# Attention rounds of a fused tower: the middle cast on GpSimd, value blocks in pairs, products for the maxima dealt anew, the late maxima at step 4

## The chip, the cores and the metric

The kernel runs on one core of a Trainium2 chip. The metric is the device time of one execution in microseconds (us), and lower is better. The core has five engines with a queue each: TensorE (PE: matmuls and transpositions), VectorE (DVE), ScalarE (ACT), GpSimd (POOL) and SyncE (SP, which only issues DMAs here). They wait for each other by semaphores alone.

## What is computed

Sixteen sequences of 512 tokens go through a small tower: embedding rows with a memory matrix ("trace"), then attention with twelve heads of 16, then a feed-forward part with GELU. The change lies in the attention, in which the keys serve as the values too:

```python
def _L0_attn_ref(x, w_qkv, w_out):
    scale = W ** (-0.5)
    qkv = x @ w_qkv
    q, k, v = jnp.split(qkv, 3, axis=2)
    attn_score = jnp.einsum('binh,bjnh->bijn', q, k) * scale
    attn_weight = jax.nn.softmax(attn_score, axis=2)
    out = jnp.einsum('bijn,bjnh->binh', attn_weight, k)
    return out.reshape(B, S, W) @ w_out

h = _L0_tok_ref(x, ...)
h = h + _L0_attn_ref(_layernorm(h), L0_attn_w_qkv, L0_attn_w_out)
h = h + _L0_ffn_ref(_layernorm(h), ...)
```

## The kernel before

The program has three phases: the tokens (to about 110 us), attention (to about 1015 us) and the feed-forward part. Attention works on one sequence of 512 tokens (a batch) in a round of 24 steps (`STEPS`). In round b the engines hold several batches at once: the scores, the exponentials and the values of batch b; the maxima of the scores of batch b + 1, which must be known before its exponentials; and the hidden rows, norms and projections ("front") of batch b + 2, with the rest of the output of batch b - 1. The rounds stand one after another: round -1 (no scores yet), 0 and 1, a loop over 2 to 11, then 12 to 15. Rounds 14 and 15 have no front part, and round 15 has no maxima to prepare. Buffers alternate with the parity of b, which is why the same work reads `wide` in one round and `q_even,k_even` in the next.

What PE does in a step is written out by hand in `sequence` of `attention_tensor`:

- `scores` (L1106): two matmuls of 512 columns, and ACT takes their exponentials (`exp`, L861).
- `max_products`: a product for the maxima (L1088, one matmul of 512 columns into bank 4 or 5 of PSUM), of which there are 48 in a round. DVE reduces each (`maxima`, L962). The product after next goes into the same bank, and so waits until this one is reduced. `MAX_AT` says how many there are in each of five places of each step: after the scores (0), after each of the two value blocks (1 and 2), between the halves of a hidden, projection or output tile (3), and at the step's end (4).
- `values` (L1119): at steps 6, 10, 14, 18 and 22, and at step 1 for the batch before, two blocks (i = 0, 1), each of four matmuls on a quarter of the array's columns, counted as eight by the profile.
- one further piece: hidden tiles `h0_tiles` (L1052, steps 1 and 2), `k_transpose` (L1080, 3 and 4), `z_transpose` (L1063, 5 and 6), `project` (L1072, 8, 10 and 11), `o_transpose` (L1127), `a_transpose` (L1133), `out_tiles` (L1140), and `max_transpose` (L1095), early (eight heads, step 17) and late (the last four heads, step 0 of the next round). They all write bank 7 of PSUM (`mb`) one after another, so each waits until ACT or DVE has emptied it.

The projected queries and keys `x` are split into three bf16 parts whose sum is the float32 value. ACT rounds `part[0]` (L836). POOL subtracts it from `x` and keeps `rest` (L772). DVE rounds `part[1]` from `rest` (`middle`, L958, steps 12, 13 and 14), and POOL subtracts again for `part[2]` (L776). SP stores the three parts and loads them into stacks (L669, L680), from which the next round's products and scores read. DVE splits the maxima themselves as well (`split_max`, L970 to L973), early ones at step 16 and late ones after the round's last product. After the transposition ACT copies them (`m_copy`, L848), and SP loads them as two more rows of the queries (`load_max`, L688).

## Time and profile before

| | |
|---|---|
| median of 3 runs | 1281.4 us (1280.87 to 1281.66) |
| the profiled execution, its own time | 1280.39 us |
| its span, first to last instruction | 1278.7 us |
| PE busy | 1143.1 us, 89% of the span |
| DVE busy | 902.6 us, 71% |
| ACT busy | 721.9 us, 56% |
| POOL busy | 402.5 us, 31% |
| mean granted TensorE clock | 0.961 of full speed |

A row of a timeline gives the start of a piece of work, its length, the engine, the line and operation, what it writes and reads, how many instructions were merged, and in brackets the idle time of the engine ahead of it with what ended it. PE's matmuls overlap: the next starts before the modelled end of the last, so distances from start to start tell the pace, and the idle time in brackets is smaller than the delay.

### The profile page before, as it was taken

To read this page: it belongs to the slowest core of one execution; us is meant where nothing else is said; L and a number is where in the kernel's file an instruction comes from. 1 tells how busy PE (TensorE), PEld (TensorE's weight loads), DVE (VectorE), ACT (ScalarE), POOL (GpSimd) and SP (SyncE) were. 2 spreads that over 40 slices of the span, in tenths; PEclk is the share of its full clock that TensorE was granted. 3 is DMA by queue.
4 is the path that set the end of the run, shared out by engine and by line. 5 is a ranking of instruction groups with operands and counts; after the bars stand their busy time and mean duration, and the time that the engine had idled before them with its cause. 6 is when DMAs were issued, how large, how long until landed. Compare 5 with 4: busy or idle time off the path is not lost.

```text
span 1278.7 us, 21429 instructions
## 1 busy us (share of the span) xinstructions
PE 1143.1 (89%) x6372; PEld 649.5 (51%) x6372; DVE 902.6 (71%) x2032; ACT 721.9 (56%) x991; POOL 402.5 (31%) x407
## 2 busy tenths in 40 slices
PE   1984679999999999999999999999998879999998
PEld 0883414334444444444444444444432359998898
DVE  4887587787787777877778787787774255666553
ACT  0761306666666666666666666666665655445552
POOL 7754351120120201202012021120201148767774
PEclk8998768999999999999999999999998979999999
DMA  6217450313334143251342314313212022222311
GB/s 186 78 53 233 103 146 26 118 45 125 95 72 122 53 105 103 70 124 53 95 111 62 124 62 86 117 57 113 83 43 82 13 87 75 74 74 79 98 57 37
DMA packets 95424, 113.12 MB, mean 88 GB/s; under 512 B 14289, under 2 KB 82608, under 8 KB 95376
## 3 DMA queue, kind: packets, MB, share of 16 engines
q1 hardware_dynamic: 91408, 103.08, 27.9%
q0 software_dynamic: 3968, 9.44, 2.7%
q8 instruction: 24, 0.39, 0.1%
q14 instruction: 24, 0.20, 0.1%
HBM read 66.07 MB, written 44.04 MB: 86 GB/s over the span
## 4 chain that ended last, share of the span: by engine, by line
PE 43%; issue 32%; DVE 9%; POOL 5%; ACT 2%; DMA 0%; POOLq 0%; DVEq 0%; SPq 0%; ACTq 0%
PE ps L1428 8%; PE ps L1119 7%; PE ps L1438 6%; PE ps L1088 6%; PE ps L1072 4%; PE ps L1106 4%; POOL part L776 3%; PE ps L1440 3%; DVE mx L962 3%; POOL rstd L764 2%; DVE part L958 1%; PE ps L1063 1%; PE ps L636 1%; PE ps L1140 1%; DVE zc L952 1%
## 5 line engine op out<-in xcount | busy, mean ns | idle before, releaser
L962 DVE TENSOR_REDUCE mx<-ps 128x1 f32<-128x512 f32 x768 | 515.8, 689 | 157.6 <-PE ps L1088 152.1
L861 ACT ACTIVATE wide<-ps 128x1024 f32<-128x1024 f32 x384 | 380.3, 1023 | 60.4 <-PE ps L1106 58.8
L1119 PE MATMUL ps<-wide,kaug 128*32 128x512 f32 x1536 | 204.4, 608 | 1.1 <-ACT wide L861 1.1
L1088 PE MATMUL ps<-k_even,q_even 96*128 96x512 bf16 x384 | 154.6, 405 | 11.5 <-DVE mx L962 10.4
L1088 PE MATMUL ps<-wide 96*128 96x512 bf16 x384 | 148.1, 387 | 8.5 <-DVE mx L962 7.1
L764 POOL TENSOR_TENSOR rstd<-ve,half 128x2 f32<-128x2 f32 x32 | 24.8, 776 | 365.1 <-DVE ve L937 365.1
L772 POOL TENSOR_TENSOR rest<-x,part 128x512 f32<-128x512 f32 x48 | 55.7, 1161 | 241.6 <-ACT part L836 241.6
L1327 POOL TENSOR_TENSOR act_lo<-wide,act_hi 128x512 fp32r<-128x512 f32 x96 | 121.9, 1302 | 4.4 <-ACT act_hi L1361 4.4
L1428 PE MATMUL ps<-zc,w0c 128*128 128x512 f32 x480 | 121.2, 405 | 2.0 <-DVE zc L650 2.0
L1358 ACT ACTIVATE wide<-ps,b 128x512 f32<-128x512 f32 x96 | 66.8, 696 | 99.1 <-PE ps L1428 99.1
L1106 PE MATMUL ps<-wide 98*128 98x512 bf16 x384 | 114.4, 381 | 2.9 <-ACT wide L861 2.9
L1106 PE MATMUL ps<-q_even,k_even 98*128 98x512 bf16 x384 | 115.7, 382 | 0.0
L1438 PE MATMUL ps<-w1c,act_hi 128*128 128x384 f32 x384 | 111.0, 360 | 0.0
L1088 PEld LDWEIGHTS ps<-k_even,q_even 96*128 96x128 bf16 x384 | 37.2, 97 | 143.0 <-DVE mx L962 109.0
L1088 PEld LDWEIGHTS ps<-wide 96*128 96x128 bf16 x384 | 36.9, 96 | 138.2 <-DVE mx L962 103.6
L1428 PEld LDWEIGHTS ps<-zc,w0c 128*128 128x128 f32 x480 | 89.9, 192 | 22.1 <-issue 2.3
L1440 PE MATMUL ps<-w1c,act_lo 128*128 128x192 f32 x384 | 96.2, 251 | 0.0
L1072 PE MATMUL ps<-zc,wqk_c 128*128 128x512 f32 x240 | 83.7, 472 | 4.1 <-DVE zc L952 2.8
L1440 PEld LDWEIGHTS ps<-w1c,act_lo 128*128 128x128 f32 x384 | 73.3, 191 | 0.7
L650 DVE TENSOR_TENSOR zc<-ps,zc 128x512 fp32r<-128x512 f32 (+1 forms) x32 | 22.0, 688 | 71.5 <-ACT zc L644 71.0
L1438 PEld LDWEIGHTS ps<-w1c,act_hi 128*128 128x128 f32 x384 | 72.1, 188 | 0.7
L776 POOL TENSOR_TENSOR part<-rest,part 128x512 bf16<-128x512 f32 x48 | 56.0, 1171 | 39.4 <-DVE part L958 39.4
(149 smaller groups left out, 1599.3 us busy)
## 6 DMA issues: line engine op xcount, KB each, us to landing
parts_d<-part SPq DMA_DIRECT2D x48, 384.0 KB, 2.6
wide<-parts_d SPq DMA_DIRECT2D x288, 64.0 KB, 2.5
q_even<-parts_d SPq DMA_DIRECT2D x144, 64.0 KB, 2.9
k_even<-parts_d SPq DMA_DIRECT2D x144, 64.0 KB, 3.0
h_d<-h SPq DMA_DIRECT2D x16, 384.0 KB, 2.4
y_d<-z_or_y SPq DMA_DIRECT2D x16, 384.0 KB, 2.8
lnxb<-lnx_d SPq DMA_DIRECT2D x15, 383.2 KB, 3.9
lnx_d<-wide POOLq DMA_DIRECT2D x8, 384.0 KB, 11.0
```

What stands on the lines that cost most here:

```text
L776: pool.tensor_tensor(part[2][:, c, :], rest[:, c, :], part[1][:, c, :], ALU.subtract).then_inc(p_lo, 1)
L861: act.activation(E[:, u % 2, s % 4, :, :], ps[:, 2 * (s % 2):2 * (s % 2) + 2, :], ACT.Exp, scale=SCALE).then_inc(a_exp, 1)
L962: dve.tensor_reduce(mx[:, k % NT, k // NT:k // NT + 1], ps[:, 4 + k % 2, :], AX_X, ALU.max, negate=True).then_inc(v_mx, 1)
L1072: last = pe.matmul(ps[:, bank, :], wqk_c[:, w, c * P:(c + 1) * P], zc0[:, z_part, :], start=(j == 0), stop=(j == len(USES) - 1))
L1088: pe.matmul(ps[:, 4 + k % 2, :], qs[par][0:ST, h, t * P:(t + 1) * P], ks[par][0:ST, h, :], start=True, stop=True).then_inc(t_mx, 1)
L1106: last = pe.matmul(ps[:, 2 * (s % 2) + i, :], ks[par][0:ROWS, h, t * P:(t + 1) * P], qs[par][0:ROWS, h, :], start=True, stop=True)
L1119: last = pe.matmul(ps[32 * j:32 * j + 32, 6, :], kaug[par][:, t, 4 * (u // 2) + j, :], E[:, u % 2, j, i, :], start=(t == 0), stop=(t == NT ...
L1327: pool.tensor_tensor(act_lo[k][:, m, :], act_s[k][:, m, :], act_hi[k][:, m, :].bitcast(F32), ALU.subtract).then_inc(f_lo, 1)
L1358: act.activation(act_s[k][:, m, :], bank, ACT.Gelu_apprx_tanh, bias=b0[:, m:m + 1]).then_inc(f_act, 1)
L1428: last = pe.matmul(ps[:, (2 * k + m) % 4, :], w0c[:, w, m * P:(m + 1) * P], zc[k][:, z_part, :], start=(j == 0), stop=(j == len(USES) - 1))
L1438: pe.matmul(bank, act_hi[k][:, m, t * P:(t + 1) * P], w1c[:, m, :, :].rearrange("p a e -> p (a e)"), start=(m == 0), stop=False)
L1440: last = pe.matmul(bank[:, 0:D], act_lo[k][:, m, t * P:(t + 1) * P], w1c[:, m, 0, :], start=False, stop=(m == HC - 1))
```

## The change

The middle part is rounded by POOL: in `split`, right behind each subtraction for `rest`, a `tensor_copy` makes `part[1]`, and the semaphore `p_mid` takes the place of `v_mid`; `middle` and its calls are gone from DVE. Both value blocks of a step now stand together, and the products of places 1 and 2 come behind them. `MAX_AT` is a table written by hand. The hidden tiles, the key transpositions and the norms' statistics move one step ahead (hidden tiles at 0 and 1, keys at 2 and 3), and the late maxima are transposed at step 4 of the next round rather than at step 0. On SP `load_max` of the late maxima stands behind `store_h0` and `load_x`. The table `MAX_AT` is shown by two of its lines:

```diff
-LATE_MAX_AT = 0
-H0_AT = (1, 2)
-KEYS_AT = (3, 4)
+LATE_MAX_AT = 4
+H0_AT = (0, 1)
+KEYS_AT = (2, 3)
-MIDDLE_AT = (12, 13, 14)
-MAX_AT = [(1, int(s in VALUES_AT + (LAST_VALUES_AT,)), int(s in VALUES_AT + (LAST_VALUES_AT,)),
-           int(s in H0_AT + PROJECT_AT + OUT_AT), int(s in PROJECT_AT + (PROJECT_AT[2] + 1, SUMS_AT[1] - 2))) for s in range(STEPS)]
+MAX_AT = [(1, 0, 0, 0, 1), (1, 0, 0, 2, 0), (0, 0, 0, 0, 0), (1, 0, 0, 0, 1),
+          (1, 0, 0, 0, 0), (1, 0, 0, 0, 0), (2, 2, 0, 0, 0), (1, 0, 0, 0, 0),
...
-                sp.wait_ge((a_hi, v_mid, p_lo)[r], 3 * (n + 1))
+                sp.wait_ge((a_hi, p_mid, p_lo)[r], 3 * (n + 1))
...
             def sequence(b, par, ahead=True, first=False, front=True, last=False):
-                load_max(b, par, 1)
                 if front:
                     store_h0(b + 2)
                 if ahead:
                     load_x(b + 3)
+                load_max(b, par, 1)
...
                 for c in range(3):
                     pool.wait_ge(a_hi, 3 * n + c + 1)
-                    wait(pool, v_mid, 3 * n)
+                    wait(pool, p_lo, 3 * n)
                     pool.tensor_tensor(rest[:, c, :], x[:, c, :], part[0][:, c, :], ALU.subtract).then_inc(p_rest, 1)
+                    wait_apart(pool, p_rest, 3 * n + c + 1, passed)
+                    wait_apart(pool, d_pt[1], 16 * n, passed)
+                    pool.tensor_copy(part[1][:, c, :], rest[:, c, :]).then_inc(p_mid, 1)
                 for c in range(3):
-                    pool.wait_ge(v_mid, 3 * n + c + 1)
+                    pool.wait_ge(p_mid, 3 * n + c + 1)
...
-            def middle(n, c):
-                dve.wait_ge(p_rest, 3 * n + c + 1)
-                wait(dve, d_pt[1], 16 * n)
-                dve.tensor_copy(part[1][:, c, :], rest[:, c, :]).then_inc(v_mid, 1)
...
                                 normalise(b + 2, 0)
+                            if s == H0_AT[1] + 2 and front:
                                 normalise(b + 2, 1)
...
                             values(b - 1, 1 - par, 5, i)
-                        max_products(1 + i)
-                    if s == LATE_MAX_AT and main:
-                        if first:
-                            pe.wait_ge(a_m, 2 * b + 1)
-                        else:
-                            pe.wait_ge(v_nm, 3 * b - 1)
-                        max_transpose(b, 1)
+                    for place in (1, 2):
+                        max_products(place)
...
                     if s in NORM_AT and front:
-                        if s == NORM_AT[0]:
+                        if s == NORM_AT[0] and main:
+                            pe.wait_ge(a_m, 2 * b + 2)
+                        elif s == NORM_AT[0]:
                             pe.wait_ge(a_kt, 2 * (b + 1) + 2)
...
+                    if s == LATE_MAX_AT and main:
+                        if not last:
+                            pe.wait_ge(a_kt, 2 * (b + 1) + 2)
+                        else:
+                            pe.wait_ge(v_nm, 3 * b - 1)
+                        max_transpose(b, 1)
```

The new lines stand a few numbers lower or higher than the old ones: scores L1104, products L1086, values L1117, hidden tiles L1050, keys L1078, norms L1061, late maxima L1093; on DVE the reductions L963, on POOL the subtractions L775 and L782 and the new cast L778.

PE at the head of round 12 (steps 0 and 1, with the late maxima's transposition `mparts` and the value blocks of the batch before), first as it was:

```order
L1106 MATMUL ps<-q_even,k_even 128x512 x2
L1088 MATMUL ps<-wide 128x512
L1095 MATMUL ps<-ident,mparts 8x128 x4
L1106 MATMUL ps<-q_even,k_even 128x512 x2
L1088 MATMUL ps<-wide 128x512
L1119 MATMUL ps<-wide,kaug 32x512 x4
L1088 MATMUL ps<-wide 128x512
L1119 MATMUL ps<-wide,kaug 32x512 x4
L1088 MATMUL ps<-wide 128x512
L1052 MATMUL ps<-M,lnxb 128x192 x2
```

and the same head now:

```order
L1104 MATMUL ps<-q_even,k_even 128x512 x2
L1086 MATMUL ps<-wide 128x512
L1050 MATMUL ps<-M,lnxb 128x192 x4
L1086 MATMUL ps<-wide 128x512
L1104 MATMUL ps<-q_even,k_even 128x512 x2
L1086 MATMUL ps<-wide 128x512
L1117 MATMUL ps<-wide,kaug 32x512 x8
L1050 MATMUL ps<-M,lnxb 128x192 x2
L1086 MATMUL ps<-wide 128x512 x2
```

The transposition of `mparts` is gone from step 0, a hidden tile stands in its place, and the eight value matmuls of step 1 stand without a product among them.

PE in steps 4 to 6 of the same round, where the second key transposition (`x`) and the normed rows (`z_or_y`) are transposed, as it was:

```order
L1080 MATMUL ps<-ident,x 128x128 x4
L1106 MATMUL ps<-q_even,k_even 128x512 x2
L1088 MATMUL ps<-wide 128x512
L1063 MATMUL ps<-ident,z_or_y 128x128 x4
L1106 MATMUL ps<-q_even,k_even 128x512 x2
L1088 MATMUL ps<-wide 128x512
L1119 MATMUL ps<-wide,kaug 32x512 x4
L1088 MATMUL ps<-wide 128x512
L1119 MATMUL ps<-wide,kaug 32x512 x4
```

and now:

```order
L1093 MATMUL ps<-ident,mparts 8x128 x4
L1104 MATMUL ps<-q_even,k_even 128x512 x2
L1086 MATMUL ps<-wide 128x512
L1061 MATMUL ps<-ident,z_or_y 128x128 x4
L1104 MATMUL ps<-q_even,k_even 128x512 x2
L1086 MATMUL ps<-wide 128x512 x2
L1117 MATMUL ps<-wide,kaug 32x512 x8
L1086 MATMUL ps<-wide 128x512 x2
```

The late maxima now stand between the keys and the normed rows, and two products come ahead of the value blocks and two behind them.

DVE between the second low part of the norm (`zc` of 64 rows, step 6) and the split of the early maxima (step 16), as it was:

```order
L962 TENSOR_REDUCE mx<-ps 128x1 x9
L958 CAST part<-rest 128x512
L962 TENSOR_REDUCE mx<-ps 128x1 x2
L958 CAST part<-rest 128x512
L980 RECIPROCAL recip<-ps 128x16
L983 TENSOR_TENSOR at<-ps,recip 128x4x64
L962 TENSOR_REDUCE mx<-ps 128x1 x3
L958 CAST part<-rest 128x512
L962 TENSOR_REDUCE mx<-ps 128x1
L970 CAST mhi<-mx 128x32
```

and POOL, which has the casts now, in the last batch ahead of its loop:

```order
L775 TENSOR_TENSOR rest<-x,part 128x512
L778 CAST part<-rest 128x512
L775 TENSOR_TENSOR rest<-x,part 128x512
L778 CAST part<-rest 128x512
L775 TENSOR_TENSOR rest<-x,part 128x512
L778 CAST part<-rest 128x512
L782 TENSOR_TENSOR part<-rest,part 128x512 x3
```

DVE's three casts of a batch have become three of POOL's nine instructions of 512 elements.

## Rows read from the trace of the kernel before

**Rows 1.** The page, costliest groups: count, then busy us, mean ns, idle, releaser.
```profile
L962 DVE TENSOR_REDUCE mx<-ps 128x1 f32<-128x512 f32 x768 | 515.8, 689 | 157.6 <-PE ps L1088 152.1
```
**Rows 2.** Waits of PE from 243 to 975 us: total us, times, longest us.
```profile
PE ps L1063 <- DVE z_or_y L946: 12.2, 13, 1.0
PE ps L1095 <- DVE mparts L973: 9.6, 14, 0.7
PE ps L1088 <- DVE mx L962: 8.4, 19, 0.6
```
**Rows 3.** Round 6: length, busy us of PE, PEld, DVE, ACT, POOL, granted clock, DMA.
```profile
506.40:559.03 52.63, 50.00 (x284) 22.39 (x283) 41.31 (x80) 33.88 (x46) 8.34 (x8) 1.00 0.29 90
```
**Rows 4.** Timeline of PE in round 6, three places where it waits.
```profile
506.85 0.38 PE L1088 MATMUL ps<-wide 96*128 96x512 bf16 x1
507.85 0.60 PE L1095 MATMUL ps<-ident,mparts 128*8 128x128 f32 x4 [0.63 <-DVE mparts L973]
...
518.50 0.38 PE L1088 MATMUL ps<-wide 96*128 96x512 bf16 x1
519.80 0.66 PE L1063 MATMUL ps<-ident,z_or_y 128*128 128x128 f32 x4 [0.93 <-DVE z_or_y L946]
...
538.02 0.60 PE L1106 MATMUL ps<-q_even,k_even 98*128 98x512 bf16 x2
539.13 0.39 PE L1088 MATMUL ps<-wide 96*128 96x512 bf16 x1 [0.52 <-DVE mx L962]
```
**Rows 5.** Timeline of PE: value blocks of round 6, then of round 15.
```profile
529.23 1.06 PE L1119 MATMUL ps<-wide,kaug 128*32 128x512 f32 x8
530.23 0.39 PE L1088 MATMUL ps<-wide 96*128 96x512 bf16 x1
530.55 1.06 PE L1119 MATMUL ps<-wide,kaug 128*32 128x512 f32 x8
531.54 0.39 PE L1088 MATMUL ps<-wide 96*128 96x512 bf16 x1
...
986.82 1.92 PE L1119 MATMUL ps<-wide,kaug 128*32 128x512 f32 x16
988.67 1.04 PE L1106 MATMUL ps<-wide 98*128 98x512 bf16 x4
```
**Rows 6.** Timeline of DVE in round 6: a cast to the middle part, the early split.
```profile
537.21 1.26 DVE L958 CAST part<-rest 128x512 bf16<-128x512 f32 x1
...
543.89 0.60 DVE L970 CAST mhi<-mx 128x32 bf16<-128x32 f32 x1
```
**Rows 7.** Timeline of POOL in round 6.
```profile
537.03 1.16 POOL L772 TENSOR_TENSOR rest<-x,part 128x512 f32<-128x512 f32 x1 [1.18 <-ACT part L836]
```
**Rows 8.** Groups of POOL by line and form, columns as in rows 1.
```profile
L806 POOL CAST w1c<-w 128x1152 fp32r<-128x1152 f32 x1 | 1.1, 1144 | 0.1
```
**Rows 9.** Timeline of all engines at the head of round 15.
```profile
974.97 2.62 POOL L808 TENSOR_TENSOR w1c<-w,w1c 128x1152 fp32r<-128x1152 f32 x1
...
975.04 2.59 DVE L973 TENSOR_TENSOR mparts<-mx,mhi 128x16 f32<-128x16 f32 x1
...
977.77 1.01 PE L1095 MATMUL ps<-ident,mparts 128*8 128x128 f32 x4 [4.24 <-DVE mparts L973]
...
979.56 3.23 PE L1119 MATMUL ps<-wide,kaug 128*32 128x512 f32 x16
```
**Rows 10.** Busy time from 978 to 980 us, columns as in rows 3.
```profile
978.00:980.00 2.00, 2.00 (x10) 0.69 (x12) 0.00 (x0) 0.90 (x2) 0.00 (x0) 0.50 0.95 276
```
**Rows 11.** Timeline of SP ahead of round 7.
```profile
548.55 1.40 SPq L688 DMA_DIRECT2D wide<-mrow  x2
...
555.12 0.43 SPq L680 DMA_DIRECT2D k_even<-parts_d  x1
```
**Rows 12.** Timeline of PE, first product of round 7.
```profile
559.46 0.38 PE L1088 MATMUL ps<-k_even,q_even 96*128 96x512 bf16 x1
```
**Rows 13.** DMA issues from 552 to 555.6 us: count, KB each, us to landing.
```profile
k_even<-parts_d SPq DMA_DIRECT2D x3, 64.0 KB, 2.4
```

More of the change, by code:

```diff
@@ L540, in tower @@
         a_hi = sem("a_hi")
-        p_rest, v_mid, p_lo = sem("p_rest"), sem("v_mid"), sem("p_lo")
+        p_rest, p_mid, p_lo = sem("p_rest"), sem("p_mid"), sem("p_lo")
         t_kt, a_kt = sem("t_kt"), sem("a_kt")
@@ L1006, in sequence @@
                                 weigh(b - 1, 1 - par, 2)
-                            if s in MIDDLE_AT and front:
-                                middle(b + 2, MIDDLE_AT.index(s))
                             if s in SUMS_AT and main:
@@ L1023, in attention_vector @@
                 z_low(0, c, bank=6 + c)
-            for c in range(3):
-                middle(0, c)
             sequence(-1, 1, main=False, first=True)
@@ L1175, in sequence @@
                             pe.wait_ge(a_h0, 2 * (b + 2) + 1)
+                        elif first and main:
+                            pe.wait_ge(a_m, 2 * b + 1)
                         elif main:
-                            pe.wait_ge(a_m, 2 * b + 2)
+                            pe.wait_ge(v_nm, 3 * b - 1)
                         h0_tiles(b + 2, i, 0)
@@ L1186, in sequence @@
                         else:
-                            pe.wait_ge(a_m, 2 * b + 2)
+                            pe.wait_ge(v_nm, 3 * b - 1)
                         k_transpose(b + 1, KEYS_AT.index(s))
                     if s in NORM_AT and front:
-                        if s == NORM_AT[0]:
+                        if s == NORM_AT[0] and main:
+                            pe.wait_ge(a_m, 2 * b + 2)
+                        elif s == NORM_AT[0]:
                             pe.wait_ge(a_kt, 2 * (b + 1) + 2)
@@ L1194, in sequence @@
                         z_transpose(b + 2, NORM_AT.index(s))
+                    if s == LATE_MAX_AT and main:
+                        if not last:
+                            pe.wait_ge(a_kt, 2 * (b + 1) + 2)
+                        else:
+                            pe.wait_ge(v_nm, 3 * b - 1)
+                        max_transpose(b, 1)
                     if s in PROJECT_AT and front:
@@ L1206, in sequence @@
                             pe.wait_ge(a_x, 3 * (b + 2) + 1)
-                        elif not last:
-                            pe.wait_ge(a_kt, 2 * (b + 1) + 2)
                         else:
```

4 rows, old and new, of the table MAX_AT are left out of this document.

## The prediction

> **What bounds the kernel now.** I read the busy times of one attention round first, then PE's waits over the attention phase, then PE's timeline, and last the neighbours of each wait. A round takes 52.63 us, and PE is busy for 50.00 of them at full clock, with DVE at 41.31, ACT at 33.88 and POOL at 8.34 [rows 3]. So PE sets the pace, and a round can shrink in two ways: PE does less, or PE waits less. There are 16 rounds, some 820 of the 1278.7 us of the span, and the change touches nothing in the feed-forward part.
>
> PE's waits are few and regular [rows 2]: 13 times for the normed rows (0.94 us on average), 14 times for the late maxima (0.69), 19 times for a bank of the products (0.44). The timeline shows one of each [rows 4]. What a wait costs is the distance from start to start less the pace without it. Two scores of 512 columns last 0.60 together and one 0.38, so a matmul of 512 columns has a pace of 0.22. The product at 506.85 should be followed at 507.07, and the transposition of the late maxima starts at 507.85: 0.78 lost where the idle time says 0.63, or 0.15 more than idle. The normed rows start 1.30 behind a product, so 1.08 are lost. Behind two scores at 538.02 the product should start at 538.46 and starts at 539.13: 0.67 lost.
>
> **The change, part by part.**
>
> *Value blocks in pairs.* With a product between, two blocks and that product take 529.23 to 531.54, 2.31 us. In round 15, which has no products, the same sixteen matmuls stand together and take 986.82 to 988.67, 1.85 us [rows 5]. The product put behind them costs 0.22 again, so a pair saves 2.31 - 1.85 - 0.22 = 0.24. The rows say where from: the product in the middle takes 0.32 to the next block and not 0.22, and the block ahead of it loses the rest. Rounds 0 to 14 have five pairs each, rounds 1 to 14 a sixth (the last values, step 1): 75 + 14 = 89 pairs, **21.4 us**. This is PE's own time, so nothing can hide it.
>
> *Late maxima at step 4.* Today DVE must reduce the last product and split the maxima while PE has two scores and one product to do. At step 4 four more steps of work lie between, over 9 us, so this wait goes whole: 0.69 + 0.15 = 0.84, in 14 rounds, **11.8 us**. ACT copies them and SP loads them for step 16, some 20 us later. On SP the load now stands behind the hidden store and the next load of `x`; these two get earlier, and it waits for nobody who is late.
>
> *Normed rows.* The hidden tiles come one step earlier, the first statistics with them, and the transposition stays at step 5 with another piece ahead of it. Its present wait of 1.08 goes. Late next is bank 7: ACT must empty the late maxima from it before the normed rows go in, with two scores and one product (0.66) as cover for a matmul's end, a copy of 512 columns and two semaphores, about 0.95 in all. I take a wait of 0.3, so 0.78 in 14 rounds (0 to 13), **10.9 us**. The ends are no wait (15.1 us) and twice mine (6.7).
>
> *The middle cast.* The wait of 0.67 at step 13 comes from DVE: its cast took 1.26 [rows 6] and started at 537.21, while POOL's subtraction ran from 537.03 to 538.19 [rows 7]; the reductions behind it, and so the product's bank, came late. Without casts on DVE it goes: 0.67 in 14 rounds, **9.4 us**. POOL pays. Its cast of 512 elements has no row. A cast of 1152 elements took 1.144 [rows 8], so about 0.5 if all goes by elements; a subtraction with two inputs takes 1.16 [rows 7], which is the upper end. I take 0.6. The last chain of a batch starts at 537.03 and is then 1.16 + 0.6 + 3 x 1.16 = 5.2 long (5.8 at the upper end), ending at 542.3. SP asks for the parts only behind the load of the early maxima, at 548.55 + 1.40 [rows 11]: 7 us of cover, so the cast costs nothing anywhere in its range.
>
> *Products dealt anew.* Their number stays 48, so PE's work is the same. DVE needs 515.8 / 768 = 0.67 for each [rows 1]. The densest stretch of the table is steps 10 to 14 with 14 products, 9.4 us of DVE and one weighing. PE has there 14 x 0.22 + 5 x 0.44 + 2 x 1.85 = 9.0, and two projections and a transposition besides, so DVE keeps up. I take 0, between a gain of 1 us a round (small bank waits of rows 2 that go) and a loss of 0.5.
>
> *Round 15.* At its head DVE's split ran for 2.59 us beside a POOL instruction of 2.62, and PE stood 4.24 us [rows 9]. Then the granted clock was 0.50, the lower of the two levels [rows 10]: sixteen value matmuls took 3.23 where 1.92 is usual [rows 5], the transposition 1.01 for 0.60. The split will be as late, but PE now asks for it at step 4, after ten score matmuls and a value pair at the pace of ACT, about 4.7 us in. The 4.24 go, and with them most of the 1.3 + 0.4 of low clock; ACT sets the pace afterwards, so I take **5.0**, between 4.2 and 5.9.
>
> The sum is 21.4 + 11.8 + 10.9 + 9.4 + 5.0 = 58.5 us. A full round should last 52.63 - 6 x 0.24 - 0.84 - 0.78 - 0.67 = 48.9. The profiled execution took 1280.4, so 1221.9; it lies 1.0 below the median of the runs, so the median should be near **1223**.
>
> **The rivals.**
>
> *A, the stacks land late in the shorter round.* The chain is load of the early maxima, store of two parts, load of the first stacks. It runs from 548.55 to the last issue at 555.12 [rows 11], lands 2.4 later at 557.5 [rows 13], and the first product that reads it starts at 559.46 [rows 12]: 1.9 us of room. Behind the chain's start PE loses two pair savings (0.48) and two products (12 before and 10 now in steps 18 to 23, 0.44), so about 1.0 is left. It speaks for A that nothing on SP gets shorter. Were it 2 us slower than today, each round would wait 1.0: 1223 + 14 = 1237.
>
> *B, POOL holds DVE at the split of the early maxima.* The cast of 543.89 took 0.60 for 32 elements [rows 6], so POOL can hold DVE there too. POOL's chain ends at 542.3 on the old clock, and the split moves to about 543.89 - 0.67 - 0.24 = 543.0: 0.7 us of room. If it is lost, DVE is held up to 1.16 in 14 rounds: 16 us, 1239, if PE has no cover at step 17. The Trainium skill (SBUF - State Buffer, "Who interferes with whom") states that VectorE in a two-port mode and GpSimd share a port pair that whoever issues first holds for the whole instruction. By that rule more work on GpSimd is more time in which DVE's remaining copies can be blocked; the 1.26 us cast and the 2.59 us split agree with it.
>
> *C, the pairs save nothing* beside products, because the array's switch from quarters to whole columns costs the same wherever it stands: 1223 + 21.4 = 1244. Against it: each pair has two switches fewer, and the rows show a price at both.
>
> *D, slower: DVE becomes the bound in bunches.* The table puts two products side by side, and a third must wait for the first to be reduced. A wait as at step 13 costs 0.67. From 58.5 / 14 / 0.67 = 6.2 such waits a round nothing is left; with seven the time is 1223 + 14 x 7 x 0.67 = 1289. Against it: DVE has 39 to 40 us of work in a round of 48.9, about 80%, and its casts were the longest pieces in it.
>
> **How the numbers follow.** Two runs of this kernel can be told apart from 0.2%, about 2.6 us. The forecast has 0.77, by itself from 1213 to 1232 (the ends of normed rows, dealing and round 15). A has 0.07, B 0.05, C 0.06, D 0.03, and 0.02 is left for something else. The range from 1213 to 1238 takes in the forecast, A and nearly B. All cases but D and a part of the rest are faster by over 0.2%: 0.96 faster, 0.01 the same, 0.03 slower.
>
> **What would show it.** Rounds of 48.9 us from start to start. In PE's timeline no idle time ahead of the late maxima, 0.3 or less ahead of the normed rows, none at step 13, and pairs of sixteen value matmuls with about 1.85 to what follows. POOL's casts at 0.5 to 1.2 us; DVE about 39 us a round; no long stand of PE at the head of round 15. The prediction is wrong if PE waits at the first product of a round (A), if DVE's casts to `mhi` take over 0.6 (B), if a pair takes 2.1 (C), or if waits of products for `mx` add up to more than 1 us a round (D).

## The result, and the profile after

The changed kernel takes 1218.2 us (median of 4 runs, 1217.7 to 1220.4), and the kernel before took 1281.5 beside it: a ratio of 0.951, with a 95% interval from 0.9494 to 0.9526. The forecast was 1223, with a range from 1213 to 1238. The profiled execution took 1217.7, with a span of 1216.0.

First the round, busy time by window as in [rows 3], of round 6 of the changed kernel (length, then PE, PEld, DVE, ACT, POOL, granted clock, DMA):

```profile
483.90:533.00 49.10, 48.27 (x285) 23.08 (x284) 38.27 (x77) 34.03 (x46) 10.04 (x11) 1.00 0.33 96
```

The round lasts 49.10 us where it lasted 52.63. PE is busy for 1.7 us less with the same matmuls (six pairs at 0.24 would make 1.4 of it), and stands idle for 0.8 us where it stood for 2.6. DVE is at 38.3 us.

The longest waits of PE from 240 to 910 us, the same rounds as in [rows 2] (us in total, times, longest):

```profile
PE ps L1138 <- ACT aT L878: 2.7, 14, 0.2
PE ps L1086 <- DVE mx L963: 1.2, 5, 0.3
PE ps L1078 <- ACT h L825: 1.1, 5, 0.2
PE ps L1061 <- ACT mrow L854: 0.6, 3, 0.2
```

The waits for DVE's normed rows and late maxima are gone from the list, and the one for a bank is a seventh of what it was; all of it stands in round 14. What is left besides are pieces of 0.2 to 0.3 us behind ACT's copies out of bank 7. PE's timeline of round 6 shows the places that the prediction named:

```profile
486.80 1.92 PE L1117 MATMUL ps<-wide,kaug 128*32 128x512 f32 x16
488.65 0.92 PE L1050 MATMUL ps<-M,lnxb 96*128 96x192 f32 x4
...
490.49 0.60 PE L1104 MATMUL ps<-q_even,k_even 98*128 98x512 bf16 x2
491.30 0.65 PE L1078 MATMUL ps<-ident,x 128*128 128x128 f32 x4 [0.22 <-ACT h L825]
...
493.77 0.39 PE L1086 MATMUL ps<-wide 96*128 96x512 bf16 x1
494.06 0.60 PE L1093 MATMUL ps<-ident,mparts 128*8 128x128 f32 x4
...
494.94 0.39 PE L1086 MATMUL ps<-wide 96*128 96x512 bf16 x1
495.47 0.65 PE L1061 MATMUL ps<-ident,z_or_y 128*128 128x128 f32 x4
```

By the prediction's way of counting (start to start, less the pace): the pair takes 1.85 to what follows. The late maxima start 0.29 behind their product, 0.07 over its pace. The normed rows start 0.53 behind theirs, so 0.31 are lost, where 0.3 was taken. The key transposition starts 0.81 behind two scores whose pace is 0.44: 0.37 lost, a wait that no term had. At step 2 the table has no product between the hidden tile and the keys, so only the scores cover ACT's copy.

POOL and SP behind the last projections of the round, which answer to [rows 7, 11]:

```profile
513.77 0.61 POOL L778 CAST part<-rest 128x512 bf16<-128x512 f32 x1 [0.26 <-POOL rest L775]
514.34 3.40 POOL L782 TENSOR_TENSOR part<-rest,part 128x512 bf16<-128x512 f32 x3
...
525.01 1.02 SPq L672 DMA_DIRECT2D parts_d<-part  x2
...
529.93 0.42 SPq L683 DMA_DIRECT2D k_even<-parts_d  x1
```

and the product of the next round that reads the last of these loads (PE's timeline):

```profile
533.39 0.38 PE L1086 MATMUL ps<-k_even,q_even 96*128 96x512 bf16 x1
```

A cast takes 0.61 and starts 0.26 to 0.33 behind its subtraction. The parts are ready at 517.74, and SP stores them at 525.01: 7.3 us of cover. The last issue that the next round's first product needs is at 529.93. With the 2.4 us of [rows 13], counted as in the prediction, it lands at about 532.3. The product starts at 533.39 with no wait, so some 1.1 us of room are left, where the prediction had about 1.0.

The head of round 15, which answers to [rows 9]:

```profile
921.74 2.65 POOL L814 TENSOR_TENSOR w1c<-w,w1c 128x1152 fp32r<-128x1152 f32 x1
921.80 2.62 DVE L974 TENSOR_TENSOR mparts<-mx,mhi 128x16 f32<-128x16 f32 x1
...
925.32 0.60 PE L1093 MATMUL ps<-ident,mparts 128*8 128x128 f32 x4
```

The split is held for 2.62 us, as before, but the transposition comes at step 4 and has no wait.

Where the span's 62.7 us went, from the starts of the rounds in the two traces: 4.5 in round 0, 46.8 in rounds 1 to 13 (3.60 each), 1.9 in round 14, 6.3 from the start of round 15 to the last value matmul, and 3.1 behind that. Round 0 gained 0.9 more than a later round; from 192 to 200 us the granted clock was 0.50 before and 0.80 now. The last piece belongs to no term. Before, the output tiles ahead of the feed-forward part ran at a lower clock; now they ran at full clock (1.00 from 960 to 964 us) and stood 2.1 us apart instead of 3.6. First the kernel before, by window (the granted clock is the number ahead of the last two) and in PE's timeline, then the changed kernel's timeline:

```profile
1020.00:1030.00 10.00, 7.90 (x28) 7.14 (x29) 1.38 (x2) 3.22 (x6) 0.00 (x0) 0.67 0.10 41
```

```profile
1020.08 2.93 PE L1140 MATMUL ps<-wout_s,aT 96*128 96x192 f32 x8 [0.67 <-ACT aT L872]
...
1023.65 2.85 PE L1140 MATMUL ps<-wout_s,aT 96*128 96x192 f32 x8
```

```profile
960.50 1.57 PE L1138 MATMUL ps<-wout_s,aT 96*128 96x192 f32 x8 [0.67 <-ACT aT L878]
962.64 1.57 PE L1138 MATMUL ps<-wout_s,aT 96*128 96x192 f32 x8
```

### The profile page after: what moved, and what is told of

It reads as the page before. It is cut to its first block, busy times and chain, and to the rows that moved or that the text cites. A ratio compares the mean times of both kernels' runs of the same rounds, so it can differ in the third digit from the quotient of the medians.

```text
span 1216.0 us, 21451 instructions
## 1 busy us (share of the span) xinstructions
PE 1114.4 (92%) x6372; PEld 658.9 (54%) x6372; DVE 856.9 (70%) x1984; ACT 722.6 (59%) x991; POOL 429.2 (35%) x455
## 4 chain that ended last, share of the span: by engine, by line
PE 74%; DVE 10%; POOL 6%; issue 5%; ACT 4%; DMA 1%; ACTq 0%; SPq 0%; DVEq 0%
PE ps L1117 15%; PE ps L1086 12%; PE ps L1104 9%; PE ps L1429 8%; PE ps L1439 6%; DVE mx L963 5%; PE ps L1070 5%; POOL tok L301 5%; PE ps L1138 4%; PE ps L1050 3%; PE ps L1441 3%; PE ps L1125 2%; ACT wide L867 1%; PE ps L639 1%; PE ps L1061 1%
## 5 line engine op out<-in xcount | busy, mean ns | idle before, releaser
L963 DVE TENSOR_REDUCE mx<-ps 128x1 f32<-128x512 f32 x768 | 503.0, 687 | 146.5 <-PE ps L1086 141.9
L1117 PE MATMUL ps<-wide,kaug 128*32 128x512 f32 x1536 | 184.7, 598 | 1.1 <-ACT wide L867 1.1
L1086 PE MATMUL ps<-k_even,q_even 96*128 96x512 bf16 x384 | 144.4, 402 | 5.6 <-DVE mx L963 4.4
L1086 PE MATMUL ps<-wide 96*128 96x512 bf16 x384 | 137.5, 383 | 4.6 <-DVE mx L963 2.6
L775 POOL TENSOR_TENSOR rest<-x,part 128x512 f32<-128x512 f32 x48 | 55.6, 1158 | 229.7 <-ACT part L842 229.7
L1104 PE MATMUL ps<-wide 98*128 98x512 bf16 x384 | 113.8, 379 | 3.1 <-ACT wide L867 3.1
L1104 PE MATMUL ps<-q_even,k_even 98*128 98x512 bf16 x384 | 115.0, 380 | 0.0
L1429 PEld LDWEIGHTS ps<-zc,w0c 128*128 128x128 f32 x480 | 89.6, 192 | 22.1 <-issue 2.4
L1117 PEld LDWEIGHTS ps<-wide,kaug 128*32 128x32 f32 x1536 | 40.1, 109 | 96.1 <-issue 84.3
L1086 PEld LDWEIGHTS ps<-k_even,q_even 96*128 96x128 bf16 x384 | 35.6, 97 | 95.7 <-DVE mx L963 58.0
L1086 PEld LDWEIGHTS ps<-wide 96*128 96x128 bf16 x384 | 34.9, 96 | 90.9 <-DVE mx L963 48.7
```

What stands on the lines that cost most here:

```text
L963: dve.tensor_reduce(mx[:, k % NT, k // NT:k // NT + 1], ps[:, 4 + k % 2, :], AX_X, ALU.max, negate=True).then_inc(v_mx, 1)
L1086: pe.matmul(ps[:, 4 + k % 2, :], qs[par][0:ST, h, t * P:(t + 1) * P], ks[par][0:ST, h, :], start=True, stop=True).then_inc(t_mx, 1)
L1104: last = pe.matmul(ps[:, 2 * (s % 2) + i, :], ks[par][0:ROWS, h, t * P:(t + 1) * P], qs[par][0:ROWS, h, :], start=True, stop=True)
L1117: last = pe.matmul(ps[32 * j:32 * j + 32, 6, :], kaug[par][:, t, 4 * (u // 2) + j, :], E[:, u % 2, j, i, :], start=(t == 0), stop=(t == NT ...
L1429: last = pe.matmul(ps[:, (2 * k + m) % 4, :], w0c[:, w, m * P:(m + 1) * P], zc[k][:, z_part, :], start=(j == 0), stop=(j == len(USES) - 1))
```

## The experiments

Two kinds of kernels: the kernel before with one part of the change, and the changed kernel with one part undone. Differences in us are those of the ratios, times 1281.5. The intervals are some 2 us to either side, so a difference of two kernels is known to some 3 us. The diffs are excerpts: `...` marks lines left out, and so do the sentences beside them.

**Pairs alone.** The products of both places behind the blocks, the table as before.

```diff
-                        max_products(1 + i)
+                    for place in (1, 2):
+                        max_products(place)
```

> The kernel before with one part of the change alone: both value blocks of a step together, the products of places 1 and 2 behind them, the old dealing kept. Theory 1 (the terms of the prediction's sum stand alone): 89 pairs x 0.24 = 21.4 us go, near 1260 us, and a pair takes 1.85 us to what follows. Theory 2 (the pairs' gain depends on the dealing): the old dealing now puts two or three products in a row behind each pair, DVE reduces one in 0.67, so PE waits for a bank behind several pairs (about 0.3 each at steps 18 to 22), and the late maxima come later and are waited for 0.1 longer; 0.7 us a round is left, near 1271 us. Theory 3 (rival C): the switch costs the same wherever it stands, 1281 us.

1274.4 us, ratio 0.9953 (0.9938 to 0.9968): 6.0 faster, not 21.4, so the second theory is nearest, though it had hoped for 10. PE's timeline shows the pair intact, and what it meets later. Two products now stand together behind every pair, and the next one waits for DVE:

```profile
544.13 1.92 PE L1119 MATMUL ps<-wide,kaug 128*32 128x512 f32 x16
545.99 0.61 PE L1088 MATMUL ps<-wide 96*128 96x512 bf16 x2
546.43 0.60 PE L1106 MATMUL ps<-q_even,k_even 98*128 98x512 bf16 x2
547.16 0.39 PE L1088 MATMUL ps<-wide 96*128 96x512 bf16 x1
```

The pair takes 1.86. The product at 547.16 starts 0.73 behind two scores whose pace is 0.44, so 0.3 are lost to a bank that is not free yet: DVE's reductions of the two products started only at 546.41. The same 0.3 is lost behind the pair of step 22, and in every second round the first scores come 0.35 late. From the starts of the rounds, a round takes 51.98 us where it took 52.59: 0.61 less, of the 1.44 that six pairs should save.

**The cast alone.** `part[1]` rounded by POOL, all else as before.

```diff
-                    wait(pool, v_mid, 3 * n)
+                    wait(pool, p_lo, 3 * n)
...
+                    pool.tensor_copy(part[1][:, c, :], rest[:, c, :]).then_inc(p_mid, 1)
...
-                dve.tensor_copy(part[1][:, c, :], rest[:, c, :]).then_inc(v_mid, 1)
```

> The kernel before with the middle cast moved from DVE to POOL and nothing else. Theory 1: the wait of 0.67 us at step 13 goes in 14 rounds, 9.4 us, near 1272 us; POOL's cast takes 0.5 to 1.2 us. Theory 2 (the wait at step 13 has another cause, or DVE's next delay takes its place): under 3 us, 1279 or more. The waits for the late maxima (0.84) and the normed rows (1.08) should be unchanged.

1268.2 us, ratio 0.9907 (0.9889 to 0.9926): 11.9 faster, where the term was 9.4. In the traces a round takes 51.89 where it took 52.59, 0.70 less where the prediction had 0.67. PE's waits from 240 to 905 us are those for the normed rows and the late maxima, as before, and none for a bank stands among them:

```profile
PE ps L1057 <- DVE z_or_y L949: 12.2, 13, 1.0
PE ps L1089 <- DVE mparts L971: 8.8, 13, 0.7
```

**The steps alone.** Hidden tiles, keys, statistics and late maxima at their new steps, and SP's new order; single blocks, the old table, and the cast on DVE. The old table is a formula over the steps, so its products between the halves of the hidden tiles move with them.

```diff
-LATE_MAX_AT = 0
-H0_AT = (1, 2)
-KEYS_AT = (3, 4)
+LATE_MAX_AT = 4
+H0_AT = (0, 1)
+KEYS_AT = (2, 3)
```

> The kernel before with the late maxima at step 4, the hidden tiles and keys one step earlier, and SP's order as in the change; dealing, casts and value blocks as before. Theory 1: the two waits go as in the sum (0.84 and 0.78 us a round), and 5 us in round 15: 27.7 us, near 1254 us, with the wait at step 13 (0.67) still there. Theory 2 (the normed rows still wait for DVE at step 5, since the casts and products in its queue are as many): 0.4 us more a round, near 1259 us.

1250.7 us, ratio 0.977 (0.9748 to 0.9791): 29.5 faster, where the three terms (11.8, 10.9 and 5.0) make 27.7. In the traces a round is 1.58 shorter, where 0.84 and 0.78 make 1.62, and 6.3 us were gained between the start of round 15 and the last value matmul. The waits from 240 to 905 us are now the other way round: those for the normed rows and the late maxima are gone, and the one for a bank stays. (The prediction puts it at step 13; in PE's order it is the first product of step 14.)

```profile
PE ps L1089 <- DVE mx L962: 6.7, 13, 0.5
...
PE ps L1096 <- ACT kaug L842: 2.5, 10, 0.3
```

**The table alone.** The new `MAX_AT` in the kernel before.

```diff
-MAX_AT = [(1, int(s in VALUES_AT + (LAST_VALUES_AT,)), int(s in VALUES_AT + (LAST_VALUES_AT,)),
+MAX_AT = [(1, 0, 0, 0, 1), (1, 0, 0, 2, 0), (0, 0, 0, 0, 0), (1, 0, 0, 0, 1),
```

> The kernel before with the new table of products and nothing else (the table puts three products of place 0 and 1 at the head, two between the hidden tile's halves at step 1 and none in step 2). Theory 1 (dealing is worth nothing by itself, as in the sum): within 3 us of 1281.5. Theory 2 (the table fits only the steps it was dealt for): a product behind the norms' statistics and the four normalisations waits for DVE, up to 0.8 us a round more, near 1293 us.

1294.3 us, ratio 1.0112 (1.0093 to 1.013): 14.4 slower. PE waits 40 times for a bank from 240 to 905 us, 36.7 us in all. The longest wait of each round, 1.6 to 2.05 us and 22.1 in all, is that of the product of step 5. The table has put a second product at the end of step 3, ahead of the one of step 4, and DVE has the norms' statistics and the normed rows to make just then (timeline of DVE and PE):

```profile
523.29 0.38 PE L1092 MATMUL ps<-wide 96*128 96x512 bf16 x1
523.46 0.61 DVE L936 BATCH_NORM_STATS2 st<-h 128x6 f32<-128x192 f32 x2
...
524.68 1.46 DVE L950 TENSOR_SCALAR z_or_y<-h,mv,rstd 128x192 f32<-128x192 f32 x4
...
526.06 1.88 DVE L966 TENSOR_REDUCE mx<-ps 128x1 f32<-128x512 f32 x3
...
526.80 0.39 PE L1092 MATMUL ps<-wide 96*128 96x512 bf16 x1 [1.60 <-DVE mx L966]
```

The reductions stand behind 1.46 us of normed rows, and PE stands for 1.60. This wait takes the place of the one for the normed rows themselves (12.2 us in the kernel before, none here). Another 11.4 us are waits of 0.95 at the end of step 13, behind a cast on DVE, where the kernel before has 6.2 us at the product after it; that place does lie in the stretch from step 10 to 14 that the prediction had checked. The last 3.2 are pieces of 0.2, most of them among the four products of step 6. In the changed kernel the hidden tiles and the first statistics are one step earlier and the cast is gone, and PE has no wait for a bank in rounds 1 to 13.

**Pairs and table together**, in the kernel before: the two edits above.

> The kernel before with the value blocks in pairs and the new table, but the middle cast on VectorE and the late maxima at step 0 as before. Theory 1 (the pairs only lacked a dealing made for them; with it the 21.4 us of the prediction come): 1281 - 21 = 1260, rounds of 51.1 us. Theory 2 (the two parts add up as they stood alone, -5.7 and +14): 1289. Theory 3 (the table mends what the pairs lose, but its bunched products meet VectorE's casts and late splits, so pairs and table together save little as long as these stay): 1272 to 1284, rounds of 52 to 53 us, with waits of products for mx left at steps 12 to 14.

1284.4 us, ratio 1.0031 (1.0019 to 1.0042): 4.0 slower. Alone they sum to 8.4 slower, so together they are 4.4 better than that and still no gain. The stands at the cast of step 13 and at step 5 remain (PE's timeline):

```profile
491.06 0.39 PE L1092 MATMUL ps<-k_even,q_even 96*128 96x512 bf16 x1 [0.95 <-DVE mx L966]
...
524.44 0.39 PE L1092 MATMUL ps<-wide 96*128 96x512 bf16 x1 [1.60 <-DVE mx L966]
```

None of the three sums named ahead of the run was met; the third was nearest, and it was just past its end.

**The changed kernel with the old table.**

```diff
-MAX_AT = [(1, 0, 0, 0, 1), (1, 0, 0, 2, 0), (0, 0, 0, 0, 0), (1, 0, 0, 0, 1),
+MAX_AT = [(1, int(s in VALUES_AT + (LAST_VALUES_AT,)), int(s in VALUES_AT + (LAST_VALUES_AT,)),
```

> The changed kernel with the table of before; pairs, cast and steps stay. Theory 1 (the dealing is worth nothing by itself, as the prediction took it): 1218 to 1221. Theory 2 (pairs need products dealt for them: alone they lost 21.4 - 5.7 = 15.7 us of their gain to waits for a bank): about 1234, with waits of products for mx of some 1 us a round in place of 1.2 us in 14 rounds.

1235.3 us, ratio 0.9643 (0.9624 to 0.9662): 17.0 slower than the changed kernel. The table that costs 14 us in the kernel before is worth 17 in the new one. The second theory had the size right, but not the form: PE's waits for a bank are 1.3 us over 240 to 905, hardly more than with the new table, and two others are there, since the places that cover the copies have changed too:

```profile
PE ps L1089 <- ACT kaug L844: 2.5, 10, 0.3
PE ps L1057 <- DVE z_or_y L948: 1.9, 10, 0.2
```

Together these three are under 6 us. Much of the rest lies in delays of 0.3 us from start to start that show as no idle time, since the next matmul starts before the modelled end of the last. In the round from 489 to 539 us four of them stand at banks or blocks: ahead of the products at 531.29 and 538.85, of the scores at 517.69 and of the value pair at 510.21. The first two are those that the pairs met when they stood alone, though DVE has no cast here. From the starts of the rounds, a round takes 49.96 us against 48.99 with the new table. That makes 12.6 over rounds 1 to 13; and 3.1 of the 17 lie behind the last value matmul, where the output tiles ran at a lower clock again (3.6 us apart), so they are not shown to be the table's.

**The changed kernel with one product back between the blocks** of each pair, in the same steps. The table is changed with it, so that one product of each value step stands in place 1, and the number of products of every step stays; these lines are left out.

```diff
-                    for place in (1, 2):
-                        max_products(place)
+                        max_products(1 + i)
```

> The changed kernel with one product of each value step back between its two blocks, the number of products in every step kept (the order of value blocks alone is undone, except that at steps 1 and 10 the product comes from another place of the same step). Theory 1 (a pair is worth its 0.24 us and nothing else depends on it): 21.4 us slower, 1239.6 us. Theory 2 (pairs matter also because they leave the products and DVE's work evenly spaced): more than 24 us slower, some 1243, with new waits for a bank. Rival C: 1218, as now.

1243.5 us, ratio 0.9711 (0.9695 to 0.9727): 25.8 slower. PE's timeline of a split pair:

```profile
496.35 1.06 PE L1117 MATMUL ps<-wide,kaug 128*32 128x512 f32 x8
497.35 0.39 PE L1086 MATMUL ps<-wide 96*128 96x512 bf16 x1
497.67 1.07 PE L1117 MATMUL ps<-wide,kaug 128*32 128x512 f32 x8
498.67 0.92 PE L1050 MATMUL ps<-M,lnxb 96*128 96x192 f32 x4
```

It takes 2.32 to what follows, 0.25 more than 1.85 and a product's 0.22. With 89 pairs these are 22 us. Of the rest, 1.8 are waits for a bank, which grew from 1.2 to 3.0 us, and 1.2 lie behind the last value matmul.

**The changed kernel with the cast back on DVE**, at steps 12 to 14.

```diff
-                    pool.tensor_copy(part[1][:, c, :], rest[:, c, :]).then_inc(p_mid, 1)
...
+                dve.tensor_copy(part[1][:, c, :], rest[:, c, :]).then_inc(v_mid, 1)
```

> The changed kernel with the middle cast back on DVE (steps 12 to 14). Theory 1 (the term of the sum): 0.67 us in 14 rounds, 9.4 us slower, 1227.6 us. Theory 2 (the shorter round leaves DVE less room, so each of the three casts of 0.42 to 1.26 us delays a bank that PE waits for): 1.5 us a round, some 21 us slower, 1239 us.

1239.7 us, ratio 0.9684 (0.9668 to 0.97): 22.3 slower, nearly twice what the cast brought in the kernel before. A round is 1.26 longer, 16.3 us over rounds 1 to 13; 4.9 more lie in round 0, where the granted clock was 0.59 for 0.80 from 192 to 200 us. PE's waits for a bank rise from 1.2 us to this, over 240 to 905 us:

```profile
PE ps L1093 <- DVE mx L966: 12.7, 15, 1.0
```

DVE's timeline has the cause: the table's products come while a cast of 1.26 us is in the queue, and the next product starts at 526.10, 0.95 late.

```profile
524.18 1.26 DVE L962 CAST part<-rest 128x512 bf16<-128x512 f32 x1
525.37 1.27 DVE L966 TENSOR_REDUCE mx<-ps 128x1 f32<-128x512 f32 x2
```

**The price of POOL's cover.** Each cast five times in the changed kernel, with a semaphore wait between each two. A first form without these waits gave no time.

```diff
+                    for j in range(4):
+                        pool.tensor_copy(part[1][:, c, :], rest[:, c, :]).then_inc(p_more, 1)
+                        wait_apart(pool, p_more, 12 * n + 4 * c + j + 1, passed)
                     pool.tensor_copy(part[1][:, c, :], rest[:, c, :]).then_inc(p_mid, 1)
```

> The changed kernel with each of GpSimd's casts done five times into the same place, so 4 x 0.61 = 2.4 us more for each third of a batch, 7.3 us more on GpSimd in a round. Only the last two of the three are in the chain behind the last projection (4.9 us); in round 6 that chain ended at 517.7 and SyncE stored the parts at 525.0, so it would end at 522.6. Theory 1 (the cast lies wholly beside other work): rounds stay at 49.0 us, and only the batches made before the first round cost something: 1221 to 1228. Theory 2 (GpSimd's time is on the path of the round, or holds VectorE): 14 x 4.9 = 69 us, 1287; if it only holds VectorE's splits a little, 1230 to 1240.

1231.7 us, ratio 0.9622 (0.9606 to 0.9638): 14.4 slower. That is above the first span (1221 to 1228), and inside the milder case of the second (1230 to 1240), but not for its reason. The rounds tell the two theories apart. Round 6 by window, then POOL's and SP's timeline behind its projections:

```profile
487.40:536.40 49.00, 48.17 (x287) 23.04 (x283) 38.31 (x76) 33.98 (x45) 17.40 (x23) 1.00 0.30 97
```

```profile
532.39 3.38 POOL L785 TENSOR_TENSOR part<-rest,part 128x512 bf16<-128x512 f32 x3
```

```profile
537.12 1.02 SPq L672 DMA_DIRECT2D parts_d<-part  x2
```

POOL is busy for 7.4 us more in the round, its chain ends 1.35 us before SP asks for the parts, and the round is as long as ever. The transposition of the late maxima in round 1 comes at 261.0 us in PE's timeline instead of 248.9: 12.1 us of the loss lie ahead of it, and 10.6 of these ahead of round 0, where the first batches are prepared with little beside. So the first theory holds for the rounds, and its estimate for the start was too small (3 to 10).

**Round 15's split.** In the kernel before, POOL waits for the last split before it makes the feed-forward weights.

```diff
+            pool.wait_ge(v_mp, 4 * B)
             pool.tensor_copy(w1c[:, :, 0, :]
```

> The kernel before, where POOL waits at the head of round 15 until DVE has split the last maxima before it prepares the feed-forward weights (one wait more, no work less). Theory 1 (the 4.24 us stand of PE comes from POOL's instruction that holds DVE's split): DVE's three small instructions take 0.2 us each, PE waits about 0.7 us as in the other rounds, its clock doesn't fall, and 4 to 6 us go: 1275 us. Theory 2 (DVE is late for another reason): no change, 1280 us.

1273.5 us, ratio 0.9946 (0.9929 to 0.9962): 6.9 faster. Not all of it is the wait's. Between the two profiled executions, 5.4 us lie from the start of round 15 to the last value matmul (34.9 us for 40.4), and 1.7 in round 0, far ahead of the edit, where the granted clock was 0.71 for 0.50 from 192 to 200 us; 0.6 is lost ahead of that. DVE's last split of round 15, and PE's transposition that needs it:

```profile
973.00 0.17 DVE L974 TENSOR_TENSOR mparts<-mx,mhi 128x16 f32<-128x16 f32 x1
```

```profile
973.32 0.60 PE L1096 MATMUL ps<-ident,mparts 128*8 128x128 f32 x4 [0.94 <-DVE mparts L974]
```

The same subtraction takes 0.17 us in place of 2.59 [rows 9], PE stands for 0.94 in place of 4.24, and its transposition takes 0.60 in place of 1.01.

**Another table.** The changed kernel with a table that has two products in the first hidden tile and more cover at step 3 and behind step 14 (half of its lines shown).

```diff
-MAX_AT = [(1, 0, 0, 0, 1), (1, 0, 0, 2, 0), (0, 0, 0, 0, 0), (1, 0, 0, 0, 1),
-          (1, 0, 0, 0, 0), (1, 0, 0, 0, 0), (2, 2, 0, 0, 0), (1, 0, 0, 0, 0),
-          (1, 0, 0, 1, 1), (1, 0, 0, 0, 0), (2, 0, 0, 1, 1), (1, 0, 0, 1, 1),
+MAX_AT = [(0, 0, 0, 2, 0), (1, 0, 0, 2, 0), (0, 0, 0, 0, 0), (2, 0, 0, 0, 0),
+          (1, 0, 0, 0, 1), (0, 0, 0, 0, 0), (2, 1, 0, 0, 0), (1, 0, 0, 0, 0),
+          (1, 0, 0, 1, 1), (1, 0, 0, 0, 0), (2, 2, 0, 0, 1), (1, 0, 0, 1, 1),
```

> The changed kernel with another table: two products between the halves of the first hidden tile in place of one behind the scores, a product more at steps 3, 15, 16, 17 and 21, fewer around steps 4, 6, 13 and 19. Theory 1 (in the changed kernel some 0.5 us of a round are still lost to places where PE has one product fewer than it needs as cover for the copy that empties bank 7): 1208 to 1214, rounds of 48.4 us. Theory 2 (PE's own work sets the round now, 48.3 of 49.1 us busy, and dealing only moves the small losses about): 1216 to 1221.

1212.4 us, ratio 0.9466 (0.9447 to 0.9486): 5.6 faster than the changed kernel. Its round 6 by window:

```profile
470.40:518.90 48.50, 47.82 (x284) 23.27 (x283) 37.98 (x77) 34.07 (x46) 10.04 (x11) 1.00 0.30 98
```

A round is 0.6 shorter. Some 7.7 us were gained by the last value matmul, and 2.4 given back behind it, where the granted clock was low again:

```profile
947.30:960.00 12.70, 9.18 (x44) 7.14 (x36) 0.80 (x3) 3.20 (x7) 2.23 (x4) 0.73 0.00 0
```

**The other table and POOL's wait together.** Both edits above in the changed kernel.

> The changed kernel with the newer table, and GpSimd waits for VectorE's last split before it makes the feed-forward weights. Theory 1 (the late maxima at step 4 already hide the split behind round 15's first steps, so the 7 us that the wait gave in the kernel before are not there a second time): as with the table alone, 1210 to 1215. Theory 2 (the held split still costs something at the head of round 15, through ACT's copies or the clock): 1206 to 1209. Slower by 1 to 4 us if the weights come late for the feed-forward part.

1211.9 us, ratio 0.9467 (0.9454 to 0.948): the same as with the table alone. The wait that was worth 5 to 7 us in the kernel before is worth nothing here, since the late maxima at step 4 hide the split already.

## Why the prediction came out as it did, point by point

Against its own time the sum was 58.5 us, and the profiled executions differ by 62.7. That total is nearer than several of its terms, and part of that is luck: the 3.1 us behind the attention and the 0.9 more in round 0 belong to no term, and the rounds alone fell a little short (3.60 each for the 3.73 of the sum). The parts alone give -6.0, -11.9, -29.5 and +14.4, which is 33 faster; together they give 63.

- **PE sets the round, which shrinks to 48.9.** Held: 48.99 on average over rounds 1 to 13.
- **Pairs, 21.4.** The price of a split is right: 0.25 per pair measured, 0.24 forecast, and 25.8 us when the products go back between the blocks. As a term of its own it is not: alone the pairs gave 6.0. The step that failed is "PE's own time, so nothing can hide it". A matmul that comes earlier can reach a bank that is not yet reduced, so more than half of the saving turned into delays (0.83 of 1.44 a round). Neither a free DVE nor the new table alone brings the saving back. With the table in the kernel before, the pairs give 10.4 (14.4 slower without them, 4.0 with). With the cast and the steps but the old table they give some 4, an estimate from 45.8 (the changed kernel with the old table) less 11.9 and 29.5; no run has the cast, the steps and the old table without the pairs. With all three they give 25.8.
- **Dealing, 0.** This is the term that was wrong, in both directions: +14.4 in the kernel before, -17.0 in the changed one. The step that failed is the check of the densest stretch of the table by counts of DVE and PE time. The damage of the table alone lies where the products meet one long piece of DVE work: the normed rows at step 5, outside that stretch, and the cast at step 13, inside it. Of the 17.0, 3.1 lie behind the attention and may be the clock's.
- **Late maxima, 11.8, and normed rows, 10.9.** Held, together with round 15: 29.5 for the steps alone, against 27.7, and 1.58 a round against 1.62. These steps were not undone in the changed kernel. The rest of a wait for bank 7 was taken at 0.3 and is 0.31. One small term was missing: the keys now wait 0.37 for ACT's copy of the hidden tile. The other table gets 0.6 a round out of such places, though not from this one alone.
- **Middle cast, 9.4.** 11.9 alone (0.70 a round, for 0.67) and 22.3 when undone in the changed kernel (1.26 a round). The mechanism held; its size depends on how tightly the products stand around it (and, in round 0, on the clock). The cast's 0.61 lies where 0.6 was taken, and its 7 us of cover is 7.3; five casts instead of one left the round unchanged.
- **Round 15, 5.0.** 6.3 from the start of round 15 to the last values. In the kernel before, POOL's wait alone brought 5.4 in the same stretch, the worth of the held split and the lower clock behind it, and left the ordinary wait of 0.94 that the late maxima at step 4 take away too: together 6.3. The upper end of 5.9 was too low.
- **Behind the attention, nothing.** 3.1 us came, with a higher granted clock over the output tiles. Why stays open, since no run was made for it; another table lost 2.4 us in the same place, and the old table 3.1.
- **Rival A (late stacks)** did not occur: no wait at the round's first product, and some 1.1 us of room. **Rival B (POOL holds DVE at the early split)** did not occur: PE has no wait for `mparts` in rounds 0 to 15, and the cast to `mhi` took under 0.2 us in rounds 0 to 14, where it had taken 0.60 in most rounds before. It took longer twice, beside POOL: 1.70 ahead of round 0 and 1.05 at the head of round 15. The split of 2.59 us that the prediction counts for the two-port rule is a subtraction with two inputs, a case of its own (below). **Rival C (pairs save nothing)** is refuted by 1.85 to what follows. **Rival D (DVE the bound in bunches)** is not what the change does as a whole (no wait for `mx` in rounds 1 to 13, 1.2 us in round 14), but it is what the table does when it stands alone, with 36.7 us of such waits and a slower kernel.

So the parts don't all add. Pairs, cast and steps do: 47.4 us alone, 45.8 together in the changed kernel with the old table. What doesn't is the table, +14.4 in one schedule and -17.0 in the other, and that is about the whole gap between 33 and 63. It needs the steps and the cast, which clear DVE's queue at the places where it deals products closely; and the pairs need both, since only with the table and a free queue are they worth what the prediction gave them. The prediction added the terms as if each had its own time.

## What to carry to other kernels

Where two engines share a pair of buffers in turn, a saving on the faster one counts only as far as the other has emptied the next buffer by then. So cost a schedule by what stands ahead of each reduction at that point, not by totals of a stretch. And when several parts of a change touch the same engine, price each of them both ways, alone and as the last one added: here the pairs were worth 6 or 26 us, and a table cost 14 or gave 17.

## What the runs showed of the hardware

- A DVE subtraction of 16 elements took 2.62 us beside a POOL instruction of 2.65, and 0.17 when POOL waited. The reductions were not held by POOL: 687 ns on average with 29.3 us of casts (48 of 0.610) more on POOL, 689 before [rows 1]:

```profile
L963 DVE TENSOR_REDUCE mx<-ps 128x1 f32<-128x512 f32 x768 | 503.0, 687 | 146.5 <-PE ps L1086 141.9 <-issue 1.1
...
L778 POOL CAST part<-rest 128x512 bf16<-128x512 f32 x48 | 29.3, 610 | 11.8 <-POOL rest L775 11.2
```

  The Trainium skill (SBUF — State Buffer, "Who interferes with whom") says both: VectorE with two inputs in SBUF contends with a GpSimd instruction that reads SBUF, and a reduction never does on this chip. The trace agrees.
- The same float32 to bf16 cast of 512 elements takes 0.61 us on POOL, and on DVE 1.26 beside POOL's subtraction but 0.48 where it met only part of one, and 0.42 with none beside it (at 526.56 and 530.56 us in the kernel with the cast back on DVE).
- Changing between matmuls on a quarter of the columns and on all of them costs some 0.1 us each way, an estimate: a product between two blocks brings two changes more and adds 0.25 to its own 0.22.
